# Eight PSUM banks as one pool, with a new timetable, in a planned attention and feed-forward kernel

## The chip, the cores and the metric

One core of one Trainium2 chip runs the kernel. The metric is the device time of one execution in microseconds (us). The kernel before took 1055.06 us, the median of 3 runs (1053.43 to 1055.85).

## The reference, cut to what matters

The input is 16 sequences of 256 tokens by 128 features, float32. It is layer-normalised, and two branches run on the result; their outputs and the input are added.

```python
x = L0_attn_input                       # (16, 256, 128)
xn = layernorm(x)
# branch a: causal attention, 16 heads of 8, rotary embedding on the input of q and k
# branch b: two layers, each: shift_token -> wqkv -> l2norm(q), l2norm(k), rotary ->
#           local attention, 8 heads of 64, window 64 -> wo, residual ->
#           shift_token -> layernorm -> a * gelu(g) with 341 hidden units -> residual
out = x + attn(xn) + two_layers(xn)
```

## The kernel before, in words

**Turns.** The 16 sequences are taken two at a time: eight turns `i` of 512 tokens, which are four tiles of 128. Each turn consists of named steps with a number `k`: `proj_qk` and `proj_v` k = 0 to 7 (tiles 0 to 3 of layer 0, then of layer 1 of branch b), `scores`, `exps`, `normalise`, `turn_lo`, `turn_hi`, `values` k = 0 to 19 (0 to 11 are branch a, 12 to 15 layer 0 and 16 to 19 layer 1 of branch b), `up` k = 0 to 5 (three per layer), and so on.

**Timetable.** `TIMES` gives every step a due time within its turn, and `PERIOD` is the distance between turns. For each engine all steps of all turns are sorted by `i * PERIOD + time`, and the engine runs them in that order. So the numbers set only the order on each engine (and, below, the choice of a bank); when a step really starts is settled by semaphores. Steps of turn i+1 stand between those of turn i. A step of the next turn is written here with a mark, as `proj_qk0'`.

**Who does what.** PE (TensorE): every product and every transpose. ACT (ScalarE): `square`, `guess`, `exps` (4 or 8 activations with a sum each), `gelu`, the evacuations `evac_v`, `evac_q`, `evac_lo` and others. DVE (VectorE): `sums`, `sines`, `cosines`, `maxima`, `invert`, `evac_k`, `evac_hi`, `evac_ob`, `hid`, `norm_h`, `add_down` and others. POOL (GpSimd): `clamp`, `newton`, `add_sines`, `scale`, `normalise`, `rotate`, `residual`.

**Two chains matter here.** A tile of branch b goes `proj_qk` (PE), `square` (ACT), `sums`, `sines`, `cosines` (DVE), `add_sines`, `clamp`, `newton`, `scale` (POOL, L480 to L499), `turn_k` and `turn_q` (PE, L930), `evac_k` (DVE) and `evac_q` (ACT), `scores` (PE). A block of attention goes `scores` (PE), `maxima` (DVE, L767), `exps` (ACT, L591), `invert` (DVE, L780), `normalise` (POOL, L506), `turn_lo` and `turn_hi` (PE, L990), `evac_lo` and `evac_hi`, `values` (PE, L1014 or L1024).

**PSUM.** `scores`, `proj_qk` and `up` need two banks (`DOUBLES`). The kernel has two tensors of two banks for them (`double0`, `double1`) and four of one bank for everything else (`single0` to `single3`). The plan gives each step, in the order of PE, the bank of its kind that the timetable says is free first. `take` makes PE wait until the bank's last holder has been emptied. All `emptied` semaphores start one higher, through one increment each on POOL at the start.

Of the kernel before, what the change touches and what calls it, by code (L numbers as in the profile page):

```python
# [79 lines left out]
PERIOD = 16232  # L80
TIMES = {
    "load": (0,),
    "stats": (326,),
    "guess_x": (1060,),
    "unit_x": (1562,),
    "residual": (18531,),
    "rotate": (1664,),
    "turn_x": (1706,),
    "evac_x": (1794,),
    "turn_rx": (4694,),  # L90
    "evac_rx": (5066,),
    "q_a": (9530,),
    "k_a": (8431,),
    "evac_qa": (9580,),
    "v_a": (12560,),
    "evac_va": (13482,),
    "mask_k": (8480, 9233, 10473, 10923),
    "proj_qk": (4269, 5080, 6419, 8465, 18249, 18549, 19219, 19922),
    "proj_v": (5481, 9333, 9738, 10163, 18704, 19256, 19949, 20448),
    "square": (4338, 5746, 6722, 8957, 18257, 18765, 19282, 19937),  # L100
    "sines": (4621, 6164, 7556, 9680, 18510, 18835, 19700, 20094),
    "cosines": (4653, 6566, 8351, 10413, 18756, 18940, 19756, 20354),
    "evac_v": (6293, 9466, 10475, 10731, 18800, 19791, 20035, 20613),
    "sums": (4941, 5835, 8588, 9548, 18469, 18946, 19596, 20357),
    "add_sines": (5719, 7260, 9061, 11778, 18787, 19667, 20137, 21265),
    "scale": (6267, 9176, 10793, 12556, 18952, 19820, 20271, 21410),
    "clamp": (5904, 6870, 9855, 9991, 18651, 18976, 19695, 20624),
    "guess": (5991, 7902, 9968, 10101, 18662, 19522, 19853, 20674),
    "newton": (6085, 8849, 10018, 12470, 18670, 19689, 20125, 20756),
    "turn_k": (7329, 9657, 11539, 12616, 19285, 20156, 20533, 21434),  # L110
    "turn_q": (7501, 11553, 11673, 13117, 19763, 20223, 20660, 21678),
    "evac_k": (8028, 10003, 12261, 13014, 19491, 20487, 20742, 21657),
    "evac_q": (8228, 11627, 12040, 13149, 19899, 20415, 20885, 21797),
    "scores": (11242, 11748, 14150, 14666, 14763, 15182, 15363, 15429, 16237, 16716, 17176, 18871, 8386, 12805, 13336,
        13732, 19951, 20565, 21182, 21899),
    "maxima": (11663, 12714, 14298, 14704, 15043, 15288, 15415, 15955, 16524, 16886, 17320, 19170, 8413, 12834, 13487,
        14037, 20245, 20856, 21253, 22263),
    "exps": (12478, 13121, 14510, 14731, 15248, 15386, 15740, 15986, 16959, 17310, 17424, 19685, 8954, 13402, 13548,
        14132, 20565, 21009, 21704, 22271),
    "invert": (12798, 13213, 14748, 15260, 15467, 15858, 16122, 16631, 17115, 17535, 17743, 19925, 9248, 13725, 14107,  # L120
        14528, 20696, 21324, 22058, 22499),
    "normalise": (12799, 13751, 14904, 15390, 15833, 16150, 16684, 17281, 17314, 18161, 18336, 20454, 9895, 13768,
        14452, 14530, 20719, 21629, 22224, 23423),
    "turn_lo": (13276, 13754, 15579, 15649, 16132, 16767, 17211, 17941, 18295, 18326, 19858, 20650, 10625, 13804,
        14557, 14808, 20749, 22020, 22483, 23727),
    "turn_hi": (13691, 13847, 15666, 15724, 16487, 17081, 17278, 18182, 18879, 19050, 20264, 20720, 11707, 14126,
        14958, 15045, 21386, 22188, 23475, 23754),
    "evac_lo": (13538, 14096, 15649, 16409, 16600, 16981, 17924, 18418, 18844, 19028, 20121, 20830, 10809, 14272,
        14670, 15177, 21033, 22051, 22484, 23889),
    "evac_hi": (13786, 14151, 15932, 16129, 16982, 17287, 17874, 18404, 19258, 19314, 20616, 21060, 12047, 14339,  # L130
        15087, 15203, 21971, 22325, 23479, 24021),
    "values": (14163, 14196, 16557, 16631, 17307, 18171, 18579, 18764, 19557, 19718, 20927, 21268, 12513, 14679, 15239,
        15283, 22226, 22424, 23927, 24131),
    "evac_oa": (14676, 16724, 18295, 19020, 19734, 21461),
    "evac_ob": (12825, 14888, 15380, 15642, 23035, 23345, 24453, 24487),
    "proj_a": (22115,),
    "add_att": (22370,),
    "wo": (15899, 24671),
    "add_wo": (16221, 24895),
    "centre": (16318, 25091),  # L140
    "copy_h": (16557, 25661),
    "var": (16780, 25783),
    "guess_h": (17157, 25884),
    "newton_h": (17234, 26062),
    "spread": (17303, 26201),
    "norm_h": (17500, 26402),
    "up": (17693, 17699, 17854, 26646, 26712, 27157),
    "gelu": (17839, 17903, 17932, 26844, 27039, 27509),
    "hid": (17839, 18019, 18083, 26857, 27423, 27894),
    "down": (18110, 29649),  # L150
    "add_down": (18184, 30388),
    "final": (31344,),
    "final_add": (31893,),
    "store": (46433,),
# [90 lines left out]
def program(nc, x, wq, wk, wv, wo_a, bo, wqkv, qs, ks, wo, lg, lb, w1, b1, w2, b2, consts, out):  # L245
# [4 lines left out]
    with ExitStack() as ctx:  # L250
# [83 lines left out]
        bank = {name: ctx.enter_context(nc.psum_tensor("ps_" + name, [P, 1024 if "double" in name else 512], F32))  # L334
                for name in BANKS}

        filled = {n: sem("filled_" + n) for n in BANKS}
        emptied = {n: sem("emptied_" + n) for n in BANKS}

# [768 lines left out]
```

## Time and profile before

| | before |
|---|---|
| median of 3 runs | 1055.06 us |
| the profiled execution, its own time | 1052.88 us |
| its span, first to last instruction | 1051.0 us |
| mean granted TensorE clock | 0.986 |
| PE busy | 998.7 us |
| DVE, ACT, POOL busy | 809.0, 789.2, 690.6 us |
| instructions | 29693 |

The profiled execution stands 2.18 us under the median. Its span leaves out 1.88 us around the first and the last instruction. PE is busy for 95% of the span, so the question for every stretch is whether PE sets its length or waits for another engine there.

### The profile page before, as it was taken

How to read it: one execution, taken by the hardware profiler on the slowest of the kernel's cores; microseconds unless marked ns; L12 is line 12 of the kernel's file. 1: busy time of each engine (PE TensorE's matmuls, PEld its weight loads, DVE VectorE, ACT ScalarE, POOL GpSimd, SP SyncE). 2: the span in 40 equal slices, each digit the busy share in tenths (PEclk: the TensorE clock that was granted, in tenths of full speed). 3: DMA queues.
4: the chain of work that ended last, by engine and by line, in shares of the span. 5: the costliest groups of instructions: out<-in, count | busy, mean ns of one | idle time of the engine just before them, and what ended most of it. 6: DMA issues, size and time to landing. Idle time of an engine off the chain costs nothing.

```text
span 1051.0 us, 29693 instructions
## 1 busy us (share of the span) xinstructions
PE 998.7 (95%) x10972; PEld 636.2 (61%) x10972; DVE 809.0 (77%) x1360; ACT 789.2 (75%) x2810; POOL 690.6 (66%) x683
## 2 busy tenths in 40 slices
PE   4999999999999999999999999999999999999986
PEld 2565566656666565765757556665666656576462
DVE  5776987868877788778887698786897778876842
ACT  3686768878688686976778786887868868697651
POOL 5765885569755797458955688556975579745650
PEclk9899999999999999999999999999999999999988
DMA  6000000000000000000000000000000000000000
GB/s 195 2 2 1 2 1 2 13 2 1 2 12 12 1 2 2 12 12 2 2 2 20 4 1 2 2 22 2 2 2 12 12 2 2 2 13 2 1 2 21
DMA packets 14936, 10.69 MB, mean 10 GB/s; under 512 B 3490, under 2 KB 14028, under 8 KB 14796
## 3 DMA queue, kind: packets, MB, share of 16 engines
q1 hardware_dynamic: 10572, 6.70, 2.2%
q10 hardware_dynamic: 4224, 2.10, 0.7%
q8 instruction: 91, 1.49, 0.6%
q14 instruction: 49, 0.40, 0.1%
HBM read 6.70 MB, written 2.10 MB: 8 GB/s over the span
## 4 chain that ended last, share of the span: by engine, by line
PE 65%; DVE 13%; ACT 10%; issue 7%; POOL 5%; POOLq 0%; DVEq 0%
PE ps_single L990 9%; PE ps_double L1067 8%; PE ps_double L917 8%; ACT PROB L591 7%; PE ps_double L963 7%; PE ps_single L1041 5%; PE ps_single L1074 4%; DVE NMAX L767 4%; DVE AN L745 3%; PE ps_single L930 3%; PE ps_double L953 3%; PE ps_single L1024 3%; PE ps_single L1014 2%; PE ps_single L923 2%; ACT SQ L553 2%
## 5 line engine op out<-in xcount | busy, mean ns | idle before, releaser
L591 ACT ACTIVATE PROB<-ps_double,NMAX 128x128 f32<-128x128 f32 (+1 forms) x1024 | 388.0, 417 | 55.9 <-DVE NMAX L767 50.2
L506 POOL TENSOR_TENSOR PROB<-PROB,RSUM 128x1024 f32<-128x1024 f32 x160 | 302.2, 1895 | 193.2 <-DVE RSUM L780 193.2
L591 ACT ACTIVATION_READ_ACCUMULATOR PROB<-ps_double,NMAX 128x1 f32 x1024 | 236.1, 231 | 0.0
L767 DVE TENSOR_REDUCE NMAX<-ps_double 128x8 f32<-128x1024 f32 (+1 forms) x160 | 195.0, 1218 | 49.1 <-PE ps_double L963 26.0
L990 PE MATMUL ps_single<-CONST,PROB 128*128 128x128 f32 x1280 | 186.3, 279 | 1.5 <-POOL PROB L506 1.2
L990 PEld LDWEIGHTS ps_single<-CONST,PROB 128*128 128x128 f32 x1280 | 144.7, 142 | 57.0 <-issue 45.2
L480 POOL TENSOR_TENSOR AN<-AN,T 128x1024 f32<-128x1024 f32 x64 | 151.4, 2365 | 24.3 <-DVE AN L745 24.3
L917 PE MATMUL ps_double<-WQKV,H 128*128 128x512 f32 x256 | 127.7, 622 | 13.5 <-DVE H L849 3.6
L499 POOL TENSOR_TENSOR AN<-AN,NN 128x1024 f32<-128x1024 f32 x64 | 121.7, 1902 | 5.3
L598 ACT ACTIVATE PT<-ps_single 128x512 f32<-128x512 f32 x160 | 97.4, 614 | 34.4 <-PE ps_single L990 34.3
L775 DVE COPY PT<-ps_single 128x512 f32<-128x512 f32 x160 | 107.8, 682 | 19.3 <-PE ps_single L990 17.3
L553 ACT ACTIVATE SQ<-ps_double 128x1024 f32<-128x1024 f32 x64 | 65.7, 1027 | 75.2 <-PE ps_double L917 72.0
L963 PE MATMUL ps_double<-KMA,QA 64*64 64x256 f32 (+1 forms) x1536 | 100.4, 343 | 0.0
L752 DVE TENSOR_REDUCE NN<-SQ 128x16 f32<-128x1024 f32 x64 | 77.1, 1205 | 25.9 <-ACT SQ L553 25.9
L1067 PE MATMUL ps_double<-HC,W 128*128 128x512 f32 (+1 forms) x192 | 91.7, 615 | 2.8 <-DVE HC L829 2.5
L737 DVE TENSOR_TENSOR T<-ps_double,SIN_B 128x512 f32<-128x512 f32 x128 | 82.0, 681 | 7.1 <-issue 5.5
L917 PEld LDWEIGHTS ps_double<-WQKV,H 128*128 128x128 f32 x256 | 45.6, 195 | 64.6 <-issue 56.9
L930 PE MATMUL ps_single<-CONST,AN 128*128 128x128 f32 x512 | 74.5, 279 | 8.3 <-POOL AN L499 8.2
L745 DVE TENSOR_TENSOR AN<-ps_double,COS_B 128x1024 f32<-128x1024 f32 x64 | 77.4, 1209 | 0.0
L930 PEld LDWEIGHTS ps_single<-CONST,AN 128*128 128x128 f32 x512 | 58.3, 143 | 25.6 <-POOL AN L499 15.4
L1024 PEld LDWEIGHTS ps_single<-PT,VB 128*64 128x64 f32 x1536 | 60.4, 137 | 12.9 <-issue 12.0
L1024 PE MATMUL ps_single<-PT,VB 128*64 128x64 f32 (+1 forms) x1536 | 67.7, 242 | 0.0
(119 smaller groups left out, 1600.9 us busy)
## 6 DMA issues: line engine op xcount, KB each, us to landing
X<-in_L_attn_input SPq DMA_DIRECT2D x8, 256.0 KB, 2.8
out<-OUT ACTq DMA_DIRECT2D x8, 256.0 KB, 2.2
WQKV<-in_L_ffn_wqkv SPq DMA_DIRECT2D x2, 768.0 KB, 6.0
W<-in_L_ffn_w SPq DMA_DIRECT2D x2, 341.0 KB
KMA<-in_constants SPq DMA_DIRECT2D x1, 640.0 KB, 5.8
WO<-in_L_ffn_wo SPq DMA_DIRECT2D x2, 256.0 KB
CONST<-in_constants SPq DMA_DIRECT2D x1, 324.0 KB, 3.2
W<-in_L_ffn_w SPq DMA_DIRECT2D x4, 64.0 KB
```

The source lines that it names most:

```text
L480: pool.tensor_tensor(an, an, T2[:, tile_slot(i, k) % 2, :], ALU.add).then_inc(rotated, 1)
L499: pool.tensor_tensor(an, an, NN[:, tile_slot(i, k) % 4, 6, :, None].to_broadcast([P, 2 * HB, DB]), ALU.mult).then_inc(qk_ready, 1)
L506: pool.tensor_tensor(p, p, RSUM[:, r, 0:2 * heads, None].to_broadcast([P, 2 * heads, 1024 // (2 * heads)]), ALU.mult).then_inc(shares_read ...
L591: ins = act.activation(p, b[:, c], ACT.Exp, bias=NMAX[:, r % 4, one], accum_out=SUM[:, r % 4, one])
L745: dve.tensor_tensor(AN[:, tile_slot(i, k) % 3, :].rearrange("p (s h d) -> p s h d", s=2, d=DB), b[:, :].rearrange("p (s h d) -> p s h d", ...
L767: dve.tensor_reduce(NMAX[:, double_slot(i, k) % 4, 0:2 * heads], b[:, :].rearrange("p (h k) -> p h k", h=2 * heads), AX_X, ALU.max, negate ...
L917: ins = pe.matmul(b[:, n * INNER:(n + 1) * INNER], h, WQKV[:, k // TILES, n * INNER:(n + 1) * INNER], start=True, stop=True)
L930: ins = pe.transpose(b[:, c * P:(c + 1) * P], AN[:, tile_slot(i, k) % 3, n:n + P], IDENT)
L963: ins = pe.matmul(banks[half][out_rows, two, block], QA[rows, i % 2, t * P + 64 * q:t * P + 64 * q + 64], KMA[rows, h0 + two.start:h0 + tw ...
L990: ins = pe.transpose(b[:, n * P:(n + 1) * P], p[:, n * P:(n + 1) * P], IDENT)
L1024: ins = pe.matmul(b[DB * half:DB * half + DB, q], vb[:, v, f:f + DB], pt[:, half, q], start=True, stop=True, tile_position=(0, DB * half))
L1067: ins = pe.matmul(b[0:m, g * N:(g + 1) * N], W1[:, layer, g * HID + h0:g * HID + h0 + m], HC_[:, :], start=True, stop=True)
```

## The change

The eight banks become one pool. A step of `DOUBLES` takes an aligned pair, the pair whose later half the timetable frees first. Any other step takes one bank: first a free one whose neighbour is held, then a free one whose neighbour is free too, then the one that is free soonest. PE now waits for each different last holder of what it takes, none to two of them. The increments at the start are gone. All due times are new, and `PERIOD` is 16321 in place of 16232.

```diff
-DOUBLE_BANKS, SINGLE_BANKS = ("double0", "double1"), ("single0", "single1", "single2", "single3")
-BANKS = DOUBLE_BANKS + SINGLE_BANKS
+BANKS = 8
 DOUBLES = ("scores", "proj_qk", "up")
...
-            bank = min(DOUBLE_BANKS if name in DOUBLES else SINGLE_BANKS, key=lambda n: free_from[n])
-            free_from[bank] = i * PERIOD + emptied_at(name, k)
-            count[bank] += 1
-            fills[bank] += name != "values"
-            self.turn[key] = (bank, count[bank], fills[bank])
+            n = self.pair_of_banks(free_from) if name in DOUBLES else self.one_bank(free_from, i * PERIOD + TIMES[name][k])
+            taken = range(n, n + (2 if name in DOUBLES else 1))
+            after = sorted({last[m] for m in taken} - {None})
+            count[n] += 1
+            fills[n] += name != "values"
+            self.turn[key] = (n, after, count[n], fills[n])
+            for m in taken:
+                free_from[m], last[m] = i * PERIOD + emptied_at(name, k), (n, count[n])
+
+    def pair_of_banks(free_from):
+        return min(range(0, BANKS, 2), key=lambda n: max(free_from[n:n + 2]))
+
+    def one_bank(free_from, now):
+        return min(range(BANKS), key=lambda n: (2 if free_from[n] > now else free_from[n ^ 1] <= now, free_from[n]))
...
         def take(e, name, i, k=0):
-            n, count, _fills = plan.turn[name, i, k]
+            for n, count in plan.turn[name, i, k][1]:
+                e.wait_ge(emptied[n], count)
+            return bank(name, i, k)
...
         def _(pool):
-            for n in BANKS:
-                pool.sem_inc(emptied[n], 1)
```

The new due times change the order on every engine a little. One turn in the steady state, on PE, from `proj_qk4` (layer 1) on; t stands for a `turn_` step, `'` for the next turn:

```
before  proj_qk4 t_lo8 t_lo9 proj_qk5 values6 proj_v4 values7 scores11 t_hi8 t_hi9 proj_qk6 proj_v5 t_k4
        values8 values9 t_q4 t_lo10 proj_qk7 proj_v6 scores16 t_k5 t_q5 t_hi10 proj_v7 proj_qk0' t_k6
        scores17 t_lo11 t_q6 t_hi11 t_lo16 t_rx' values10 scores18 values11 proj_qk1' t_hi16 t_k7 t_q7
        proj_v0' scores19 t_lo17 proj_a t_hi17 values16 values17 t_lo18 proj_qk2' t_hi18 t_k0' t_lo19 t_q0'
after   proj_qk4 t_x' proj_v4 t_lo8 proj_qk5 t_lo9 values6 values7 scores11 proj_v5 proj_qk6 t_hi8 t_k4
        proj_v6 t_q4 t_hi9 values8 scores16 proj_qk7 t_k5 t_q5 values9 t_lo10 proj_qk0' t_hi10 scores17
        t_k6 t_q6 t_lo11 values10 scores18 proj_v7 t_hi11 t_rx' proj_qk1' t_lo16 values11 t_k7 t_hi16 t_q7
        t_lo17 t_hi17 scores19 values16 values17 t_lo18 proj_v0' t_hi18 proj_a proj_qk2' q_a' t_k0' t_lo19
```

And from `scores0` to `turn_lo15`, where `` ` `` marks the turn before:

```
before PE   scores0 t_k2 t_q1 t_q2 t_hi12 scores1 values12 v_a t_k3 scores13 t_q3 t_lo0 scores14 down1` t_hi0
            scores15 t_lo1 t_lo13 t_hi1 t_hi13 scores2 values0 values1 t_lo14 scores3 values13 scores4 t_lo15
after PE    scores0 t_k2 t_hi12 t_q2 scores1 scores13 values12 down1` t_k3 v_a scores14 t_q3 t_lo0 final`
            t_hi0 t_lo1 scores15 scores2 t_hi1 t_lo13 scores3 values0 values1 scores4 t_lo14 t_hi13 t_lo15
before ACT  evac_v2 gelu3` evac_v3 gelu4` evac_lo12 gelu5` evac_q1 evac_q2 exps0 exps1 evac_q3 exps13
            evac_lo0 exps14 store` evac_lo1 exps15
after ACT   evac_lo12 gelu4` evac_v2 evac_v3 evac_q1 gelu5` gelu3` guess3 evac_q2 exps0 exps1 exps13
            evac_q3 exps14 evac_lo0 evac_lo1 exps15
before DVE  ... maxima15 invert14 evac_hi1 add_down1` maxima2 evac_hi13 invert15
after DVE   ... evac_va evac_hi0 invert13 final_add` maxima15 invert14 evac_hi1 maxima2 invert15
```

POOL keeps the same work between `add_sines4` and `normalise19`, but `normalise16` goes from ahead of `newton7` to behind `add_sines7`, `clamp1'` from ahead of `normalise19` to behind it, and `residual` from behind `normalise10` to ahead of `clamp3`. Late in a turn PE now runs `up4 up5 up3` in place of `up3 up4 up5`, and ACT and DVE follow.

## Rows read from the trace of the kernel before

**Rows 1.** The page: busy time of each engine, and one group (busy, mean ns).
```profile
PE 998.7 (95%) x10972; PEld 636.2 (61%) x10972; DVE 809.0 (77%) x1360; ACT 789.2 (75%) x2810; POOL 690.6 (66%) x683
...
L1024 PE MATMUL ps_single<-PT,VB 128*64 128x64 f32 (+1 forms) x1536 | 67.7, 242 | 0.0
```

**Rows 2.** Windows: length, busy PE, PEld, DVE, ACT, POOL, clock, DMA.
```profile
402.00:527.00 125.00, 122.55 (x1371) 78.13 (x1370) 100.49 (x168) 98.52 (x351) 86.07 (x85) 1.00 0.02 6
...
484.00:524.20 40.20, 38.80 (x500) 26.85 (x492) 36.12 (x53) 32.69 (x111) 38.06 (x41) 1.00 0.01 2
477.39:520.86 43.47, 42.07 (x482) 27.05 (x482) 37.20 (x53) 34.33 (x112) 37.60 (x44) 1.00 0.01 2
520.86:602.05 81.19, 80.16 (x886) 51.05 (x886) 63.14 (x116) 64.17 (x240) 48.00 (x42) 1.00 0.03 8
419.62:442.71 23.09, 22.97 (x387) 16.75 (x386) 17.29 (x29) 22.35 (x101) 10.71 (x7) 1.00 0.05 15
...
422.90:440.10 17.20, 17.20 (x298) 12.52 (x290) 13.10 (x22) 16.82 (x88) 7.59 (x4) 1.00 0.06 18
```

**Rows 3.** Waits of PE, 402 to 526.6 us: total, times, longest.
```profile
PE ps_double L917 <- DVE AN L745: 0.5, 1, 0.5
PE ps_double L917 <- ACT PROB L591: 0.4, 1, 0.4
```

**Rows 4.** Timeline of PE in turn 3: start, length, line, shape, count.
```profile
477.39 1.98 PE L917 MATMUL ps_double<-WQKV,H 128*128 128x512 f32 x4 [0.45 <-DVE H L849]
...
488.28 1.02 PE L923 MATMUL ps_single<-WQKV,H 128*128 128x512 f32 x2
489.14 0.60 PE L930 MATMUL ps_single<-CONST,AN 128*128 128x128 f32 x4
...
491.17 0.60 PE L990 MATMUL ps_single<-CONST,PROB 128*128 128x128 f32 x4
491.91 1.96 PE L917 MATMUL ps_double<-WQKV,H 128*128 128x512 f32 x4
...
497.23 1.02 PE L923 MATMUL ps_single<-WQKV,H 128*128 128x512 f32 x2
498.71 1.96 PE L917 MATMUL ps_double<-WQKV,H 128*128 128x512 f32 x4 [0.45 <-DVE AN L745]
...
513.02 0.66 PE L990 MATMUL ps_single<-CONST,PROB 128*128 128x128 f32 x4
513.51 1.06 PE L1032 MATMUL ps_single<-WAT,OA 128*128 128x128 f32 x8
```

**Rows 5.** Timeline of POOL: start, turn 3, last turn.
```profile
1.26 0.10 POOL L449 MEMSET MEAN<- 128x1 f32 x1 [0.84 <-POOLq L1095]
...
509.11 1.90 POOL L506 TENSOR_TENSOR PROB<-PROB,RSUM 128x1024 f32<-128x1024 f32 x1
...
518.91 1.90 POOL L506 TENSOR_TENSOR PROB<-PROB,RSUM 128x1024 f32<-128x1024 f32 x1
...
1007.59 1.90 POOL L506 TENSOR_TENSOR PROB<-PROB,RSUM 128x1024 f32<-128x1024 f32 x1
```

**Rows 6.** Timeline of ACT and DVE in turn 3, and of DVE at the end.
```profile
438.72 0.63 ACT L598 ACTIVATE PT<-ps_single 128x512 f32<-128x512 f32 x1
...
440.14 0.20 DVE L780 RECIPROCAL RSUM<-SUM 128x8 f32<-128x8 f32 x1
...
1043.47 0.75 DVE L838 SCALAR_TENSOR_TENSOR HIDT<-ps_double,B,GEL 85x512 f32<-85x512 f32 x1 [0.95 <-ACT GEL L621]
```

**Rows 7.** Timeline of PE: first turn and last turn.
```profile
27.14 1.97 PE L930 MATMUL ps_single<-CONST,AN 128*128 128x128 f32 x8 [4.44 <-POOL AN L499]
...
1007.69 1.09 PE L930 MATMUL ps_single<-CONST,AN 128*128 128x128 f32 x8 [1.76 <-POOL AN L499]
1009.53 0.64 PE L953 MATMUL ps_double<-MASKS,IDENT_B 64*64 64x512 bf16 x4 [0.74 <-ACT QB L576]
...
1042.49 2.90 PE L1074 MATMUL ps_single<-HIDT,W 128*128 128x512 f32 x6
```

More of the change, by code:

```diff
@@ L74, in shape_constants @@
     return at, np.ascontiguousarray(np.concatenate([a for _, a in parts], 1).astype(f))
-PERIOD = 16232
+PERIOD = 16321
 TIMES = {
     "load": (0,),
[L83 to L154, printed above, removed]
@@ new lines @@
+    "stats": (2492,),
+    "guess_x": (3050,),
+    "unit_x": (3620,),
+    "residual": (13293,),
+    "rotate": (3942,),
+    "turn_x": (4292,),
+    "evac_x": (4537,),
+    "turn_rx": (7690,),
+    "evac_rx": (8042,),
+    "q_a": (9481,),
+    "k_a": (10420,),
+    "evac_qa": (10116,),
+    "v_a": (15411,),
+    "evac_va": (15872,),
+    "mask_k": (11276, 11477, 11738, 12249),
+    "proj_qk": (6648, 7731, 9428, 11250, 20580, 20934, 21394, 22679),
+    "proj_v": (9040, 11657, 11917, 12855, 20697, 21334, 21787, 23655),
@@ new lines @@
+    "wo": (18551, 27158),
+    "add_wo": (18713, 27609),
+    "centre": (18753, 27622),
+    "copy_h": (18836, 28039),
+    "var": (18919, 28206),
+    "guess_h": (19048, 28397),
+    "newton_h": (19216, 28493),
+    "spread": (19357, 28579),
+    "norm_h": (19478, 28620),
+    "up": (19838, 20126, 19984, 29710, 29178, 29186),
+    "gelu": (19960, 20418, 20290, 30468, 29217, 29988),
+    "hid": (20307, 20437, 20342, 30743, 29509, 30222),
+    "down": (20459, 31513),
+    "add_down": (20577, 31900),
@@ L155 @@
+    "final": (31927,),
+    "final_add": (32530,),
+    "store": (32852,),
 }
@@ L223, in __init__ @@
         self.turn = {}
-        count, fills, free_from = dict.fromkeys(BANKS, 0), dict.fromkeys(BANKS, 0), dict.fromkeys(BANKS, -1)
+        count, fills, free_from, last = [0] * BANKS, [0] * BANKS, [-10 ** 9] * BANKS, [None] * BANKS
         for key in self.steps["tensor"]:
@@ L332, in program @@
         IDENT = table("ident")
[L334 to L338, printed above, removed]
+        two_banks = [ctx.enter_context(nc.psum_tensor(f"ps{n}", [P, 1024], F32)) for n in range(BANKS // 2)]
+        filled = [sem(f"filled{n}") for n in range(BANKS)]
+        emptied = [sem(f"emptied{n}") for n in range(BANKS)]
         x_loaded = [sem("x_loaded0"), sem("x_loaded1")]
@@ L584, in _ @@
                         full(act, "turn_hi", *old)
-                    b = bank[plan.turn["scores", i, k][0]]
+                    b = bank("scores", i, k)
                     for half in range(2):
@@ L782, in _ @@
                     u, part = divmod(k, 3)
-                    b = bank[plan.turn["values", i, 2 * k][0]]
+                    b = bank("values", i, 2 * k)
                     o = OA[:, i % 2, tokens(2 * u + (part > 0))]
@@ L797, in _ @@
                         full(dve, "wo", i - 1, layer)
-                    b = bank[plan.turn["values", i, A_DOUBLES + k][0]]
+                    b = bank("values", i, A_DOUBLES + k)
                     dve.tensor_copy(OB[:, layer, :, tokens(t)], by_tile(b[:, :])).then_inc(
@@ L1003, in _ @@
                         take(pe, "values", i, k)
-                    b, pt = bank[plan.turn["values", i, k if opens_output(k) else k - 1][0]], PT[:, double_slot(i, k) % 2]
+                    b, pt = bank("values", i, k if opens_output(k) else k - 1), PT[:, double_slot(i, k) % 2]
                     if kind == "a":
```

61 lines of the change are left out of this document (51 added, 10 removed).

## The prediction

> **What bounds the kernel now.** The page comes first: PE is busy for 998.7 of 1051.0 us and no other engine for more than 809.0 [rows 1]. A reader could stop at "PE-bound", but a new order cannot shorten PE's work, only its pauses, so I looked for where PE sets the pace. The windows [rows 2] answer that. In the steady state a turn lasts 43.47 + 81.19 = 124.66 us, from one `proj_qk4` to the next (477.39 to 602.05). I cut it at the steps where PE waits for somebody, and three stretches with different bounds appear.
>
> A, `proj_qk4` to `turn_lo19`, 43.47 us. POOL is busy for 38.06 of the 40.20 us from 484.00 to 524.20; the rest are short gaps between its instructions. It works off four tiles of layer 1, two of the next turn and five `normalise` without a real pause. PE reaches `turn_lo19` at 520.86, just as `normalise19` ends (518.91 + 1.90) [rows 5]. POOL sets the length.
>
> C, `scores0` to `turn_lo15`, 23.09 us. ACT is busy for 16.82 of 17.20 us [rows 2]: five long `exps` and the evacuations between them. It leaves `exps15` at about 438.8, but `invert15` runs on DVE only at 440.14 [rows 6], because `add_down`, `maxima2` and `evac_hi13` stand ahead of it; then `normalise15` takes 1.90, and PE goes on at 442.71.
>
> B, `turn_lo19` to the next turn's `scores0`, and D, `turn_lo15` to `proj_qk4`: together 81.19 - 23.09 = 58.10 us, B 23.4 and D 34.7. Here PE runs nearly without a pause (80.16 of 81.19 over B, C and D) and sets the length.
>
> Where does PE wait for a bank? The list of waits shows 0.5 us for `cosines` and 0.4 for `exps` in front of L917 [rows 3], but the timeline shows more, since the weight load behind a wait cannot be hidden. A `proj_v` is followed by the next step after 0.86 us (488.28 to 489.14), the one ahead of `proj_qk0'` after 1.48 (497.23 to 498.71): 0.62 lost. `turn_lo10` is followed after 0.74 (491.17 to 491.91) where a transposing step takes 0.44 to 0.49 (513.02 to 513.51): 0.25 to 0.30 lost [rows 4]. With `proj_qk6` like that one and `proj_qk2'` like `proj_qk0'`, 1.8 us a turn stand in A, all for a pair of banks. `scores4` and `scores7` lose another 0.4 in C and D.
>
> **The change part by part.** *The bank waits.* In the new plan each pair that a `proj_qk` of A takes was left earlier: `proj_qk0'` takes the banks of `turn_k5` and `turn_q5`, `proj_qk6` those of `turn_lo8` and `turn_lo9`. But the 1.8 us of A are not on the path: POOL sets A. What counts there is what POOL does. The sum of its work from `add_sines4` to `scale7` is the same (the swap of `normalise16` lies inside), so `turn_k7` comes as before, near 32 us after `proj_qk4`. Then comes something new: `turn_lo17` now stands ahead of `scores19`, and it needs `normalise17`, which POOL starts at 509.11 and ends at 511.0, 33.6 after 477.39, with the handover 33.7 [rows 5]. From there to `turn_lo19` the old order took 520.86 - 513.02 = 7.84 with 0.8 of waits in it; the new one has the same steps without these waits, plus `scores19` (1.35), `proj_v0'` (0.86) and `q_a'` (0.86): 10.1, and 0.2 for `normalise18`. A becomes 44.0 to 44.1, plus 0.6. In return A now hides `turn_x'` (0.44) and `q_a'` (0.86), 1.3 us of PE's work that stood in B and D, and `normalise19` is ready before it is asked for (0.25 sooner, `clamp1'` having gone behind it).
>
> *B* loses `q_a` (0.86) and gains `turn_q1` (0.44), and `up3` takes again the pair of `up4`, 3.4 us after it, which `hid4` has hardly left: I add 0.1. Minus 0.3.
>
> *C.* ACT does the same from `exps0` to `exps15`. `exps0` comes later: `gelu3`, the table load and `guess3` now stand closer ahead of it; I put it at 3.6 us behind `scores0` in place of 3.3. But `add_down` is out of DVE's way and `maxima2` is done while ACT works, so the 1.3 us between `exps15` and `invert15` shrink to 0.1. 23.09 + 0.3 - 1.2 = 22.2, minus 0.9. PE loses `turn_q1` and `values13` here and gains `final`, 1.0 less in sum (`values13` is 1.06: 67.7 us over 64 steps [rows 1]), so it still fits.
>
> *D* gains `values13` (1.06) and loses `final` and `turn_x'` (0.88): plus 0.2. The wait for `scores7`'s pair (0.2) goes, and `turn_lo7` now stands between `down0` and `proj_qk4`, which waits 0.45 for `add_down` [rows 4]: minus 0.4. Minus 0.4.
>
> A turn changes by 0.6 - 0.3 - 0.9 - 0.4 = -1.0 us, seven times -7.0.
>
> *Start.* POOL is idle for 0.84 us ahead of L449 [rows 5], in which the program's own start and seven increments lie. Six go: at most 0.7, I take 0.45. PE then waits 4.44 us ahead of `turn_k0` [rows 7], and `q_a` now stands in that hole: -0.86. C and D of turn 0 give another -1.2. Sum -2.5.
>
> *End.* In the last turn nothing hides a late step. `scores19` starts at 1009.53, 1.84 after `turn_k7` [rows 7]; now it stands behind `turn_lo17`, which needs the `normalise17` that ends at 1007.59 + 1.90 [rows 5]: 1010.5, plus 0.95. `down1` starts at 1042.49 on `hid3`, while `hid5` ends at 1044.22 [rows 6, 7], so its first two thirds (1.7 us) run under `hid5`. In the new order `hid3` is the last, and `down1` begins with it: plus 1.7. Sum +2.65.
>
> *The second wait.* Followed through the timetable, 145 of the 272 steps that take a pair wait for two holders, not one. No row shows this very wait. The nearest two are far apart: `proj_a` waits for six outputs and a bank and still follows its neighbour after 0.49 [rows 4], so seven waits that are met already cost nothing; and POOL's increments are at most 0.84/7 = 0.12 each [rows 5], 17 us for 145. I take nothing, since these waits are PE's own, like those of `proj_a`; a pair freed late is counted above. The Trainium skill, Advanced Engine Details and Errata, section Network/Comms, gives 50 to 100 ns for a sequencer's read of a semaphore. By that figure the 145 would be an estimated 7 to 15 us and the sum no gain at all; the row with seven waits in 0.49 us speaks against it.
>
> The sum is -7.0 - 2.5 + 2.65 = -6.9 us, 1052.88 to 1046.0 for the profiled execution, which stands 2.18 under the median; against the median of the runs it is 1055.06 - 6.9 = 1048.2 us.
>
> **The rivals.** *First, the full gain.* The bank waits vanish and POOL does not hold A back, for instance because `add_sines4` starts sooner. Then a turn gains 2.2 us and the whole 15.4 in place of 7.0: 1040. For it: all the waits named are for pairs. Against it: `normalise19` meets PE within 0.1 us. The Trainium skill, Perfetto Trace Analysis, section Optimizing Tensor Performance, says that independent groups of matmuls should rotate through different banks so that one's evacuation overlaps the next; that is this rival, and in A the trace does not bear it out.
>
> *Second, slower: ACT comes late into C.* Everything from `exps0` to `exps15` hangs on its start. If `scores1`, `scores2` or `scores13` get their pairs late (`scores2` takes the bank that `final_add` empties, behind `evac_hi0` on DVE), or `guess3` waits for a `clamp3` behind `residual` on POOL, then `exps15` is late by as much, in every turn. It decides once `exps0` begins more than 4.6 us after `scores0`; at 5.6 us C is 24.2, a turn gets 1.0 longer, turn 0 loses 2.0 of its gain, and 7.0 - 0.5 + 2.65 makes 1064. `exps0` starts 3.3 behind `scores0` now (419.62 to 422.90). For it: ACT has 0.38 us to spare in 17.20 [rows 2].
>
> *Third, slower by the second wait*, at half its upper bound: 1048.2 + 8.5 = 1057.
>
> *Fourth, no change*: A grows by 1.2 rather than 0.6 and C shrinks by 0.5, so that a turn gives nothing, and start and end cancel: 1055.
>
> **How the numbers follow.** A measurement of this kernel can tell 0.2%, 2.1 us, from no change. Chances: the sum above 0.43, own range 1044 to 1052; full gain 0.18; ACT late 0.19; second wait 0.05; no change 0.15. The time is that of the likeliest, 1048. The range goes from the full gain, 1040, to 1060 on the side of the second rival; I leave 1 in 10 out on either side. Faster 0.60, same 0.16, slower 0.24.
>
> **What would show it.** The distance of two `proj_qk4` is 123.7 us. `turn_lo17`, not `turn_lo19`, waits for POOL. `scores0` to `turn_lo15` takes 22.2. PE's L917 waits neither for `cosines` nor `exps` by more than 0.1 a turn. In the last turn `down1` waits for `hid3`. I am wrong if A grows by over 1.5, if `exps0` starts over 4.6 us behind `scores0`, or if PE shows gaps ahead of L953 and L917 whose holders had long been emptied.

## The result and the profile after

The changed kernel takes 1039.18 us (median of four executions, 1038.51 to 1039.62), the kernel before beside it 1054.24 (1053.34 to 1055.85). The ratio is 0.9855, 95% interval 0.9838 to 0.9872: 15.1 us faster. I forecast 1048.0 with a range of 1040 to 1060, so the sign was right and the gain more than twice what I gave; the time lies 0.8 us below the range. The profiled execution took 1038.51 us with a span of 1036.6; all numbers below are of its trace, where a line number of before has grown by 13.

The page after, busy time by engine and the two groups of waits that the change is about (the columns as before):

```profile
PE 987.4 (95%) x10972; PEld 635.2 (61%) x10972; DVE 815.3 (79%) x1360; ACT 790.0 (76%) x2810; POOL 690.9 (67%) x683
...
L930 PE MATMUL ps<-WQKV,H 128*128 128x512 f32 x256 | 123.7, 606 | 2.6 <-ACT H L549 1.8
...
L966 PE MATMUL ps<-MASKS,IDENT_B 64*64 64x512 bf16 (+1 forms) x640 | 61.0, 356 | 9.5 <-ACT PROB L604 4.4
```

PE executes the same 10972 matmuls as in [rows 1] but is busy for 11.3 us less. In a steady turn at full clock it is 0.75 us less (42.07 + 80.16 before, 42.50 + 78.98 after), so some of what was waiting must have stood as busy time in this view; that makes 5.2 us in seven turns, and the rest lies at the two ends, where the clock differs (below). The windows of turn 3 answer to [rows 2]: A, the rest of the turn, C.

```profile
469.09:512.75 43.66, 42.50 (x489) 28.08 (x489) 37.31 (x54) 35.94 (x115) 38.76 (x44) 1.00 0.01 2
512.75:592.08 79.33, 78.98 (x883) 50.30 (x881) 63.88 (x115) 62.67 (x237) 47.04 (x42) 1.00 0.03 9
536.04:557.84 21.80, 21.47 (x356) 15.97 (x356) 16.99 (x28) 21.40 (x99) 12.26 (x10) 1.00 0.09 27
```

The waits of PE in the same turn answer to [rows 3] (total, times, longest). The waits for a `proj_qk` pair (L930 now) are gone:

```profile
PE ps L966 <- ACT PROB L604: 0.6, 2, 0.3
PE ps L966 <- ACT QB L589: 0.4, 1, 0.4
```

Two `proj_qk4` lie 122.98 to 123.01 us apart in all seven turns; before it was 124.66 to 124.68 in five of them, 124.93 and 124.24 in the last two. Cut at the same steps as in the prediction:

| stretch | before | after | change | forecast |
|---|---|---|---|---|
| A, `proj_qk4` to `turn_lo19` | 43.47 | 43.67 | +0.20 | +0.6 |
| B, `turn_lo19` to `scores0` | 23.43 | 23.28 | -0.15 | -0.3 |
| C, `scores0` to `turn_lo15` | 23.09 | 21.80 | -1.29 | -0.9 |
| D, `turn_lo15` to `proj_qk4` | 34.68 | 34.25 | -0.43 | -0.4 |
| turn | 124.66 | 123.00 | -1.66 | -1.0 |
| seven turns | | | -11.6 | -7.0 |
| start, up to the first `proj_qk4` | 103.39 | 100.09 | -3.3 | -2.5 |
| end, from the last `proj_qk4` | 75.1 | 75.6 | +0.5 | +2.65 |

PE in A after (answers to [rows 4]; start, length, line, shape, count). 502.54 is `turn_lo17` with `turn_hi17`, 503.56 the mask of `scores19`, 509.74 `proj_qk2'`, 511.45 `q_a'`, 512.75 `turn_lo19`:

```profile
502.54 1.09 PE L1003 MATMUL ps<-CONST,PROB 128*128 128x128 f32 x8
503.56 0.41 PE L966 MATMUL ps<-MASKS,IDENT_B 64*64 64x512 bf16 x4
...
508.84 1.06 PE L1045 MATMUL ps<-WAT,OA 128*128 128x128 f32 x8
509.74 1.88 PE L930 MATMUL ps<-WQKV,H 128*128 128x512 f32 x4
511.45 1.02 PE L917 MATMUL ps<-RXT,WAT 128*128 128x512 f32 x2
512.31 0.60 PE L943 MATMUL ps<-CONST,AN 128*128 128x128 f32 x4
512.75 0.60 PE L1003 MATMUL ps<-CONST,PROB 128*128 128x128 f32 x4
```

From `turn_lo17` to `turn_lo19` PE needs 10.21 us; I had worked out 10.1, and 0.2 for `normalise18`. POOL hands over `normalise17` at 502.5, and `normalise19` no longer decides (its end at 511.97, `turn_lo19` at 512.75). POOL in that stretch (answers to [rows 5]):

```profile
494.53 2.37 POOL L493 TENSOR_TENSOR AN<-AN,T 128x1024 f32<-128x1024 f32 x1
496.86 1.91 POOL L519 TENSOR_TENSOR PROB<-PROB,RSUM 128x1024 f32<-128x1024 f32 x1
498.71 1.91 POOL L512 TENSOR_TENSOR AN<-AN,NN 128x1024 f32<-128x1024 f32 x1
500.57 1.91 POOL L519 TENSOR_TENSOR PROB<-PROB,RSUM 128x1024 f32<-128x1024 f32 x1
...
510.07 1.90 POOL L519 TENSOR_TENSOR PROB<-PROB,RSUM 128x1024 f32<-128x1024 f32 x1
```

The end of C on DVE and POOL (answers to [rows 6]). 553.39 is `maxima2`, 555.43 `invert15`, 555.71 `normalise15`:

```profile
553.39 1.21 DVE L780 TENSOR_REDUCE NMAX<-ps 128x4 f32<-128x1024 f32 x1
555.43 0.20 DVE L793 RECIPROCAL RSUM<-SUM 128x8 f32<-128x8 f32 x1 [0.82 <-ACT PROB L604]
...
555.71 1.90 POOL L519 TENSOR_TENSOR PROB<-PROB,RSUM 128x1024 f32<-128x1024 f32 x1 [1.28 <-DVE RSUM L793]
```

DVE now stands idle for 0.82 us until `exps15` ends, where before it was busy with `add_down`, `maxima2` and `evac_hi13` until 1.28 us after the end of `exps15`. That is the 1.3 us.

The last turn (answers to [rows 7]):

```profile
1003.41 1.09 PE L1003 MATMUL ps<-CONST,PROB 128*128 128x128 f32 x8 [2.62 <-POOL PROB L519]
...
1019.63 6.86 PE L1080 MATMUL ps<-HC,W 128*128 128x512 f32 x12 [0.78 <-DVE HC L842]
...
1028.19 2.82 PE L1087 MATMUL ps<-HIDT,W 128*128 128x512 f32 x6 [1.71 <-DVE HIDT L851]
```

`down1` does wait, for the last of its inputs. `turn_lo19` and `turn_hi19` wait 2.62 us for POOL; in the kernel before PE came there so late that they waited 0.42.

### The profile page after: what moved, and what is told of

Read it like the earlier page. It is cut to its first block, busy times and chain, and to the rows that moved or that the text cites. A ratio compares the mean times of both kernels' runs of the same rounds, so it can differ in the third digit from the quotient of the medians.

```text
span 1036.6 us, 29730 instructions
## 1 busy us (share of the span) xinstructions
PE 987.4 (95%) x10972; PEld 635.2 (61%) x10972; DVE 815.3 (79%) x1360; ACT 790.0 (76%) x2810; POOL 690.9 (67%) x683
## 4 chain that ended last, share of the span: by engine, by line
PE 60%; POOL 21%; ACT 8%; issue 6%; DVE 4%; POOLq 0%; ACTq 0%; DVEq 0%
PE ps L1003 9%; PE ps L1080 8%; POOL AN L493 6%; POOL AN L512 6%; POOL PROB L519 6%; PE ps L976 6%; PE ps L1054 6%; ACT PROB L604 5%; PE ps L1037 5%; PE ps L930 4%; PE ps L1087 4%; PE ps L936 3%; PE ps L966 3%; PE ps L943 2%; PE ps L1072 2%
## 5 line engine op out<-in xcount | busy, mean ns | idle before, releaser
L604 ACT ACTIVATE PROB<-ps,NMAX 128x128 f32<-128x128 f32 (+1 forms) x1024 | 388.4, 435 | 52.5 <-DVE NMAX L780 51.7
L604 ACT ACTIVATION_READ_ACCUMULATOR PROB<-ps,NMAX 128x1 f32 x1024 | 252.7, 248 | 0.0
L780 DVE TENSOR_REDUCE NMAX<-ps 128x8 f32<-128x1024 f32 (+1 forms) x160 | 194.1, 1217 | 25.2 <-PE ps L976 12.0
L1003 PE MATMUL ps<-CONST,PROB 128*128 128x128 f32 x1280 | 186.1, 277 | 8.9 <-POOL PROB L519 5.6
L1003 PEld LDWEIGHTS ps<-CONST,PROB 128*128 128x128 f32 x1280 | 143.7, 141 | 71.4 <-issue 57.4
L930 PE MATMUL ps<-WQKV,H 128*128 128x512 f32 x256 | 123.7, 606 | 2.6 <-ACT H L549 1.8
L788 DVE COPY PT<-ps 128x512 f32<-128x512 f32 x160 | 108.0, 679 | 17.6 <-PE ps L1003 15.8
L611 ACT ACTIVATE PT<-ps 128x512 f32<-128x512 f32 x160 | 93.5, 625 | 35.4 <-PE ps L1003 23.5
L976 PE MATMUL ps<-KMA,QA 64*64 64x256 f32 (+1 forms) x1536 | 100.4, 343 | 0.0
L1080 PE MATMUL ps<-HC,W 128*128 128x512 f32 (+1 forms) x192 | 88.8, 606 | 0.8 <-DVE HC L842 0.8
L930 PEld LDWEIGHTS ps<-WQKV,H 128*128 128x128 f32 x256 | 45.5, 193 | 46.2 <-issue 42.1
L936 PE MATMUL ps<-WQKV,H 128*128 128x512 f32 x128 | 68.1, 613 | 1.6 <-ACT PT L611 0.8
```

The costliest lines, as they stand in the source:

```text
L604: ins = act.activation(p, b[:, c], ACT.Exp, bias=NMAX[:, r % 4, one], accum_out=SUM[:, r % 4, one])
L780: dve.tensor_reduce(NMAX[:, double_slot(i, k) % 4, 0:2 * heads], b[:, :].rearrange("p (h k) -> p h k", h=2 * heads), AX_X, ALU.max, negate ...
L788: dve.tensor_copy(PT[:, double_slot(i, k) % 2, 1, :], b[:, :]).then_inc(empties("turn_hi", i, k), 1)
L930: ins = pe.matmul(b[:, n * INNER:(n + 1) * INNER], h, WQKV[:, k // TILES, n * INNER:(n + 1) * INNER], start=True, stop=True)
L936: pe.matmul(b[:, :], h, WQKV[:, k // TILES, 2 * INNER:3 * INNER], start=True, stop=True).then_inc(fills("proj_v", i, k), 1)
L976: ins = pe.matmul(banks[half][out_rows, two, block], QA[rows, i % 2, t * P + 64 * q:t * P + 64 * q + 64], KMA[rows, h0 + two.start:h0 + tw ...
```

## The experiments

"The changed kernel" in the comparisons below is the run above, 1039.18 us; it was not run again beside the experiments. The kernel before was, and took 1053.04 to 1053.60 us there, where it took 1054.24 above. A difference of about 1 us between two medians therefore shows nothing by itself, and the distances inside the traces decide.

**1. The timetable alone.** The kernel before, with two double and four single banks, and the new PERIOD and TIMES.

```diff
-PERIOD = 16232
+PERIOD = 16321
-    "stats": (326,),
+    "stats": (2492,),
...
```

> The kernel before with nothing changed but PERIOD and TIMES: the new timetable on the old layout, two double banks and four single ones taken in turn. Theory: the new order lives on pairs that the old layout has not free. I followed the double and single banks of the old layout through the new order with the ends of exps, cosines and hid that the trace of the changed kernel shows: in a steady turn six takes come 2.65, 2.47, 2.37, 2.28, 2.07 and 1.68 us before their bank is empty (scores13, proj_qk0 of the next turn, proj_qk6, scores3, scores18, scores4). If about half of that sum of 13.5 us reaches the path, a turn is 129 to 130 us in place of 123.0 and the whole 1080 to 1110, slower than the kernel before. Rival: the gain is the order's (add_down out of the way of invert15, q_a in the first hole, turn_q1 and turn_x moved), and the pool adds little: 1039 to 1046.

Measured: 1241.33 us, ratio 1.1777 (1.1745 to 1.181), 188 us slower. A turn lasts 147 to 151 us. The waits of PE in one turn, 560.92 to 708.79:

```profile
PE ps_double L953 <- ACT PROB L591: 6.3, 3, 2.4
PE ps_double L953 <- DVE AN L745: 3.2, 2, 2.3
PE ps_double L917 <- DVE AN L745: 2.5, 1, 2.5
PE ps_double L917 <- ACT PROB L591: 2.5, 1, 2.5
PE ps_double L1067 <- DVE HIDT L838: 1.4, 1, 1.4
PE ps_double L953 <- DVE HIDT L838: 1.3, 1, 1.3
```

All six are waits for a pair, 17.2 us of the 24.9 by which this turn of 147.9 is longer than one of the changed kernel. Going through the turn step by step, `proj_qk6` lost 2.7, `proj_qk0'` 2.6, `scores18` 2.2, `scores13` 2.8, `scores3` 2.5 and `scores6` 1.7 us, each with its bank left 0.14 to 0.15 us earlier. Five of the six places were those expected; the sixth was `scores6`, not `scores4`. My halving of the sum was wrong: these six lost 14.5 us where the takes were 13.5 us early. Another 10 us that I had not foreseen came at other steps, singles and pairs, among them `scores0` (1.4), `up1` (1.6) and `proj_v3'` (1.0). The rival, that the gain is the order's, is out: this order needs four pairs.

**2. The pool alone.** The changed kernel with the old PERIOD and TIMES.

```diff
-PERIOD = 16321
+PERIOD = 16232
-    "stats": (2492,),
+    "stats": (326,),
...
```

> The changed kernel with PERIOD and TIMES of the kernel before: the pool of eight banks under the old order. Theory: the pair waits of the old order (1.8 us in A, 0.4 in C and D) go, but those of A were not on the path, and the pool hands a few single steps a bank that is still held: by the ends in the trace of before turn_q4 comes 2.4 us, turn_lo10 1.6, values0 1.2 and scores14 0.9 us before their bank is empty. A turn gets 0.5 to 2 us longer: 1056 to 1068. Rival 1, the pool alone removes waits: a turn gets 0.4 to 2.2 us shorter, 1037 to 1050. Rival 2, the second wait costs: both this kernel and the one with doubled waits get slower by the same price for each wait.

Measured: 1116.58 us, ratio 1.0599 (1.0583 to 1.0614), 63 us slower and far more than I gave; a turn lasts 132.5 to 134.1 us. The first four waits of PE in 506.61 to 640.55:

```profile
PE ps L943 <- DVE OA L802: 1.4, 1, 1.4
PE ps L1027 <- ACT PROB L604: 1.3, 1, 1.3
PE ps L1027 <- DVE KB L772: 1.0, 1, 1.0
PE ps L1045 <- ACT PT L611: 0.8, 1, 0.8
```

None is for a pair: `turn_q4` waits for the bank of `values8`, `values0` for one of the pair of `scores15`, `values8` for `turn_k4`, `proj_a` for `turn_lo17`. `turn_q4` and `values0` were expected, `turn_lo10` and `scores14` were expected and did not wait like this. The four are 4.5 of the 9.3 us by which this turn is longer than one of the kernel before; the rest was not followed step by step. The hand-out goes by the due times of the timetable, and where these stray from the real ends it gives a single step a bank that is still held. The old layout, with the singles apart from the pairs, did not have these meetings. So neither part gives anything alone: the pool costs 8 to 9 us a turn, the timetable 23 to 26, and together they take 1.66 off. How much of the gain of the pair belongs to which part is no sensible question here.

**3. `invert15` late.** The changed kernel, `invert15` behind `maxima3` on DVE.

```diff
-        16846, 23125, 23936, 24787, 25877),
+        17240, 23125, 23936, 24787, 25877),
```

> The changed kernel with one step of DVE moved: invert15 runs behind maxima3, no longer ahead of it. Theory: C is the chain exps15, invert15, normalise15, turn_lo15, and its gain came from DVE being free when exps15 ends. maxima3 waits for scores3 and takes 1.21 us, so invert15 starts 1.3 to 1.5 us later; C grows from 21.8 to 23.1 to 23.3, a turn from 123.0 to 124.3, the whole by 9 to 12 us to 1048 to 1051. Rival: C is PE's or ACT's own work and invert15 has cover: 1039 to 1041, C stays at 21.8.

Measured: 1047.32 us, ratio 0.9943 (0.9928 to 0.9958), 8.1 above the changed kernel. `invert15` starts 1.26 us later (20.66 behind `scores0`, 19.40 before the edit), C grows to 22.89, a turn to 124.0 to 124.2; A and B stay. PE now waits ahead of `turn_lo15`:

```profile
563.19 1.53 PE L1003 MATMUL ps<-CONST,PROB 128*128 128x128 f32 x12 [0.93 <-POOL PROB L519]
```

The mechanism of C is shown, 1.09 us for 1.26; the total came 0.7 us below my range. It is the largest single term of the gain: the delay of this one reciprocal of 0.20 us costs 1.1 us in each turn, 7 to 8 of the 15 us.

**4. Every bank wait twice.**

```diff
             for n, count in plan.turn[name, i, k][1]:
-                e.wait_ge(emptied[n], count)
+                for _again in range(2):
+                    e.wait_ge(emptied[n], count)
```

> The changed kernel with every wait for a bank's last holder issued twice; the second one is always met. That is 1171 waits more on TensorE, eight times the 145 that the change adds. Theory: a met wait is read while earlier matmuls still run and costs nothing that counts: 1039 to 1042, and distance of two proj_qk4 123.0 to 123.3. Rival, the second wait has a price on the path: at 50 ns for each it would be 1098, at 0.12 us 1180; anything above 1045 would mean that the 145 waits of the change cost over 0.7 us.

Measured: 1046.88 us, ratio 0.9937 (0.9923 to 0.9952), 7.7 above the changed kernel. Both my theory (nothing) and the rival's prices are off: a met wait, one whose semaphore already stands high enough, costs something, but little. The turn grows from 123.00 to 123.79 on average for 146 waits more. Of these 23 stand in B, which grows by 0.28 us (23.28 to 23.56), and 39 in D, which grows by about 0.32 (34.25 to 34.54 to 34.70): 8 to 12 ns each where PE sets the pace. C, with 30, stays at 21.80, where ACT sets the pace; A, with 55, grows by 0 to 0.56 us from turn to turn, 0.15 on average. The rest of the 7.7 us is in the start: D of the first turn is 2.05 longer, and the granted clock from 60 to 100 us was 0.91 there (0.96 in the changed kernel). Of the 18 second waits a turn that the change adds, 7 stand in B and D; at 10 ns they cost 0.07 us a turn, about 0.5 us in all, and all 145 at 12 ns would be 1.7. The 50 to 100 ns of the Trainium skill, Advanced Engine Details and Errata, section Network/Comms, are not what a met wait costs in this instruction stream.

**5. The parts of `down` in the order in which they come.**

```diff
-                    for c, (h0, m) in enumerate(HC):
+                    for n, c in enumerate((1, 2, 0) if k else (0, 2, 1)):
+                        m = HC[c][1]
                         taken(pe, "up", i, k * len(HC) + c)
-                        ... start=c == 0, stop=c == len(HC) - 1)
+                        ... start=n == 0, stop=n == len(HC) - 1)
```

> The changed kernel with the three parts of down taken in the order in which the timetable makes them: 1, 2, 0 in layer 1 and 0, 2, 1 in layer 0, no longer 0, 1, 2. Theory: in the last turn down1 stands idle until hid3, which is the last of its three inputs; with hid3 as the last part, the two others (0.86 us each) run under gelu3 and hid3. The end gets 1.6 to 1.9 us shorter, 1037.3 to 1037.7, and a turn in the middle stays at 123.0, since down1 stands there 7 us behind up3. Rival: add_down or DVE sets the end, 1039.

Measured: 1037.52 us, ratio 0.9857 (0.9834 to 0.988), 1.7 below the changed kernel's median; but the ratio to the kernel before beside it is that of the changed kernel (0.9855), so the times show no gain and the trace must decide. In it:

```profile
1026.82 2.91 PE L1088 MATMUL ps<-HIDT,W 128*128 128x512 f32 x6
...
1027.79 0.75 DVE L851 SCALAR_TENSOR_TENSOR HIDT<-ps,B,GEL 128x512 f32<-128x512 f32 x1 [0.96 <-ACT GEL L634]
...
1032.03 0.69 DVE L868 TENSOR_TENSOR OUT<-ps,X 128x512 f32<-128x512 f32 x1 [0.75 <-PE ps L1094]
```

`down` now starts before `hid3`. From the end of `hid3` to `final_add` it takes 1032.03 - 1028.54 = 3.49 us, in the changed kernel 1033.31 - 1028.05 = 5.26. That is 1.77 us less, and it is the +1.7 of my end term, shown at this place.

**6. PE kept busy in two pauses of the last turn, kernel before.**

```diff
                 elif name in ("turn_k", "turn_q"):
-                    pe.wait_ge(qk_ready, nth("scale", i, k))
                     b = take(pe, name, i, k)
+                    if name == "turn_k" and i == turns - 1 and k in (6, 7):
+                        busy(b, 256, 256, 256)
+                    pe.wait_ge(qk_ready, nth("scale", i, k))
```

`busy` issues a matmul of the given columns on any input; the step overwrites its result.

> The kernel before with three matmuls of 128x256 more in front of turn_k6 and of turn_k7 in the last turn alone, written to the bank that the step overwrites, while TensorE would wait for POOL (1.5 and 1.8 us). Theory: what kept scores19 to turn_lo19 long in the last turn was TensorE's clock after these pauses (0.73 and 0.50 in the two stretches of 4 us from 1007), not a wait. With the pauses filled the granted clock stays at 1.00 there, scores19 to turn_lo19 shrinks from 9.5 to 8.2 to 8.7 us, and the span by 0.8 to 1.6 us. Rival: the clock falls all the same, or the stretch was long for another reason: 9.5 stays.

Measured in one execution: 1050.77 us. The stretch in question, 1007 to 1015 us, in the kernel before and, below it, with the pauses filled:

```profile
1007.00:1011.00 4.00, 2.57 (x42) 2.13 (x46) 1.40 (x3) 2.47 (x13) 3.62 (x3) 0.73 0.00 0
1011.00:1015.00 4.00, 4.00 (x43) 3.88 (x36) 1.22 (x1) 1.98 (x10) 0.76 (x1) 0.50 0.03 6
```

```profile
1007.00:1011.00 4.00, 3.06 (x66) 2.67 (x67) 1.90 (x4) 1.98 (x11) 3.63 (x3) 1.00 0.01 4
1011.00:1015.00 4.00, 4.00 (x68) 3.75 (x67) 2.32 (x5) 3.54 (x18) 0.29 (x2) 1.00 0.01 2
```

And `turn_lo19` in its timeline:

```profile
1016.91 1.09 PE L996 MATMUL ps_single<-CONST,PROB 128*128 128x128 f32 x8 [1.56 <-POOL PROB L506]
```

The clock stays at the upper of its two levels, 2.4 GHz, and 43 matmuls in 4 us become 68. `scores19` to `turn_lo19` takes 7.88 us in place of 9.48, shorter than the 8.2 to 8.7 expected, and ends in a wait for POOL of 1.56, where the changed kernel waits 2.62. The span falls by 2.1 us, 1.6 of it behind the last `proj_qk4` and 0.5 in the start, which the edit does not touch. So what made this stretch long before was the clock behind PE's pauses at `turn_k6` and `turn_k7`.

**7. POOL late ahead of `normalise17`.**

```diff
                 elif name == "normalise":
+                    if k == 17:
+                        pool.memset(IDLE[:, :], 0.0)
```

> The changed kernel with one instruction more on POOL, a memset of 128x514 (0.53 us in the start of the program) in front of normalise17 in every turn. Theory: POOL still sets A up to turn_lo17, and TensorE from there on: turn_lo17 comes 34.0 behind proj_qk4 in place of 33.45, a turn lasts 123.5, the whole is 1042.5 to 1043.5. Rival, the first of the prediction (POOL does not hold A back, TensorE sets all of it): 1039.2 and 123.0 stay.

Measured: 1045.37 us, ratio 0.9927 (0.9902 to 0.9952). A turn lasts 123.43 to 123.50. POOL and PE in turn 3:

```profile
502.50 0.54 POOL L517 MEMSET IDLE<- 128x514 f32 x1
502.99 1.91 POOL L522 TENSOR_TENSOR PROB<-PROB,RSUM 128x1024 f32<-128x1024 f32 x1
```

```profile
504.95 1.09 PE L1006 MATMUL ps<-CONST,PROB 128*128 128x128 f32 x8 [0.53 <-POOL PROB L522]
```

`turn_lo17` comes 33.90 behind `proj_qk4` (33.45), A lasts 44.12 (43.67), B, C and D stay: 0.45 us of POOL's time become 0.45 us of the turn, so POOL sets A up to `turn_lo17` and the mechanism of my first rival is out. The turns give 3 us of the 6 by which it is slower than the changed kernel. The time is above my range because the start took 0.6 us more and the ups of layer 1 in the last turn 8.49 us (6.86 in the changed kernel), at a granted clock of 0.50.

**8. Everything together.** The changed kernel with the edit of 5 and more matmuls in pauses.

```diff
+                if i == turns - 1 and k == 1:
+                    busy(two_banks[2][:, 512:1024], *{"centre": (512, 128), "var": (256,), "spread": (512,)}.get(name, ()))
+                if (name, i, k) == ("up", turns - 1, 4):
+                    busy(two_banks[2][:, 512:1024], 256)
...
+                    if (name, i, k) == ("turn_k", 0, 0):
+                        busy(b, 512, 512)
```

> The changed kernel with the order of down as in the kernel beside it, and with matmuls whose result is overwritten where TensorE pauses: two of 128x512 in front of turn_k0 of the first turn, and in the last turn 512+128 columns in front of centre, 256 in front of var, 512 in front of spread, 256 in front of up4, all of layer 1. Theory: the low clock behind such pauses costs time at both ends. Without it spread takes 1.1 in place of 2.1 us, the first three parts of the ups lose 1.3 us, and scores12 of the first turn starts at full clock, 1 to 2 us: with the 1.8 of down 1033 to 1036. Rival: filling does not hold the clock up, or the matmuls themselves stand in the way: 1037.4 or more.

Measured: 1034.22 us, ratio 0.9823 (0.9801 to 0.9845), the fastest of all. In the timeline `turn_k0` with `turn_q0` and `k_a` of the first turn, `spread` and the ups of the last:

```profile
26.65 1.09 PE L953 MATMUL ps<-CONST,AN 128*128 128x128 f32 x8
...
29.64 0.70 PE L925 MATMUL ps<-RXT,WAT 128*128 128x512 f32 x1
...
1015.35 1.16 PE L1082 MATMUL ps<-CONST,HRSTD 128*128 128x128 f32 x8 [0.31 <-DVE HRSTD L837]
...
1017.29 5.42 PE L1090 MATMUL ps<-HC,W 128*128 128x512 f32 x12 [0.35 <-DVE HC L842]
```

`spread` takes 1.16 us (2.08 in the changed kernel), the ups 5.42 (6.86), `k_a` starts at 29.64 (31.22). From `wo1` to `final` it is 21.0 in place of 25.15 us, 1.77 of it by the order of `down`. The first `proj_qk4` comes at 98.77 (100.09). A turn stays at 122.97 to 122.99.

**9. `normalise16` back in front of `newton7`.**

```diff
-        16719, 16959, 23710, 24074, 25067, 25971),
+        16719, 16959, 23300, 24074, 25067, 25971),
```

> The changed kernel with normalise16 back in front of newton7, where it ran before the change; on POOL add_sines7 is then followed at once by scale7, which needs its result. Theory: A is 0.4 us shorter than I forecast because the new order puts other work between such pairs: in the rows of POOL a step that needs the one before it starts 0.08 us after its end, one that does not starts 0.04 to 0.05 us before it. With one such pair back turn_k7 and turn_lo17 come 0.10 to 0.15 us later and two proj_qk4 lie 123.1 to 123.15 apart (123.0 now). Rival: POOL's short gaps do not add up to the distance, 123.0 stays.

Measured in one execution: 1040.71 us. `turn_lo17` comes 0.07 to 0.10 us later and two `proj_qk4` lie 123.04 to 123.13 apart, 123.07 on average. `add_sines7` and `scale7` as neighbours:

```profile
496.45 2.36 POOL L493 TENSOR_TENSOR AN<-AN,T 128x1024 f32<-128x1024 f32 x1
498.88 1.90 POOL L512 TENSOR_TENSOR AN<-AN,NN 128x1024 f32<-128x1024 f32 x1
```

`scale7` starts 0.07 us after the end of `add_sines7`; with `normalise16` between them each step started 0.04 to 0.06 before the end of the one ahead. `turn_k7` did not move (31.83), against what I had expected: the effect on `turn_lo17` is there, somewhat smaller than forecast. The distances show it; the single time, 1.5 us above the changed kernel, could not.

**10. ACT late ahead of `exps0`.**

```diff
                 elif name == "guess":
+                    if k == 3:
+                        act.activation(IDLE[:, :], XT[:, :], ACT.Copy)
```

> The changed kernel with one copy of 128x512 more on ACT (0.5 us apart, by the rows) in front of guess3 in every turn. It prices the lateness of exps0 on which my second rival rested. Theory: ACT is busy without a pause from gelu5 to exps15, so exps0 starts 0.5 us later, C grows from 21.8 to 22.2 to 22.3, and a turn lasts 123.4 to 123.5: 1042 to 1043.5. Rival: the wait for maxima0 covers it, C grows by 0.2 or less and the time stays below 1040.5.

Measured: 1042.29 us, ratio 0.9892 (0.9876 to 0.9909). `exps0` starts 3.70 behind `scores0` (3.26), C is 22.10 (21.80), a turn 123.26 to 123.30. ACT in turn 4:

```profile
539.67 0.63 ACT L579 ACTIVATE IDLE<-XT 128x512 f32<-128x512 f32 x1
540.20 0.20 ACT L582 ACTIVATE NN<-NN 128x16 f32<-128x16 f32 x1
540.44 0.31 ACT L584 ACTIVATE NN<-NN,LIFT_C 128x16 f32<-128x16 f32 x1
540.65 0.58 ACT L592 ACTIVATE QB<-ps 128x512 f32<-128x512 f32 x1
541.13 0.36 ACT L607 ACTIVATE PROB<-ps,NMAX 128x128 f32<-128x128 f32 x1
```

Of 0.44 us of lateness 0.30 arrive at the end of C. The chain of my second rival is real; the change did not set it off. The turns give 2.0 us, less than the 0.4 to 0.5 a turn expected; that the time falls into my range is luck, since the start gives another 0.6 and the end, which the edit does not touch, 1.6. The 1.6 us stand behind `turn_lo19` of the last turn, which waits 2.62 us for POOL as in the changed kernel, but is then slower (1.09 us there):

```profile
1005.97 1.81 PE L1006 MATMUL ps<-CONST,PROB 128*128 128x128 f32 x8 [2.62 <-POOL PROB L520]
```

The granted clock from 1006 to 1011 was 0.66; in the changed kernel it was 1.00 from 992 to 1015.

## Why the prediction came out too high

The trace execution got 14.4 us faster where I had summed to 6.9. The miss of 7.5 is 4.6 in the turns, 2.2 at the end, 0.8 at the start. No stretch of the table had the wrong sign. In the turns the mechanisms held and two terms were mis-sized, A and C; at the end a mechanism was missing.

*A, forecast +0.6, measured +0.20.* Right: POOL sets A, now up to `turn_lo17` (experiment 7), and 10.2 us of PE's work follow it. Mis-sized: I took POOL's work as unchanged in length because the same steps are in it. Its short gaps changed: from `add_sines4` to the end of `scale7` it is 25.06 us before and 24.83 after. Before, three `scale` stood directly behind the `add_sines` that they need, now one does (experiment 9 restores one such place and gets 0.08 of it back). So `turn_lo17` came at 33.45, not 33.7, and from there to `turn_lo19` it was 10.21, not 10.1 and 0.2 for `normalise18`. That is 0.4 a turn, 2.8 in all.

*C, forecast -0.9, measured -1.29.* The mechanism, `invert15` free of what stood ahead of it, is shown by experiment 3. Mis-sized: I had `exps0` 0.3 us later behind the table load and `guess3`, and 0.1 of wait left ahead of `invert15`. `exps0` came at 3.26 (3.30 before), although the table load does stand right ahead of it, and `invert15` followed `exps15` at once. 0.4 a turn, 2.7 in all.

*B and D*, forecast -0.3 and -0.4, measured -0.15 and -0.43: B took back 1.0 us in seven turns, and no run here says why.

*End, forecast +2.65, measured +0.47.* Here the mechanism failed, not only a size. Its two terms were right: `scores19` came 0.84 later (0.95), and the last output 1.77 later behind `hid3` (1.7, experiment 5). What I left out is that the durations in the last turn of before were not those of the same instructions elsewhere. I shifted rows that ran at a lowered clock as if their length were fixed. In the profiled execution PE kept its full clock from 992 to 1015 us, `turn_lo19` came at 42.35 behind `proj_qk4` in place of 43.11 (-0.76), in spite of the later `scores19`, `spread` took 2.08 in place of 1.81 (+0.27), the ups 6.86 in place of 7.66 (-0.80), and the wait for `hid3` gave +1.77: +0.48. Experiment 6 shows the first of these in the kernel before, without the change, and `turn_lo19` comes at 42.32 to 42.42 in six other traces of the new order too (42.81 with POOL late). The -0.80 of the ups is not shown to belong to the new order: in traces of that same order they take 6.80 to 8.49. Nor is the full clock behind `turn_lo19`: in experiments 3, 9 and 10 it fell there, and up to `wo1` it took 5.3 to 5.7 us, where the changed kernel took 4.06. By 1.2 to 1.6 us the end in the changed kernel's trace was a favourable one.

*Start, forecast -2.5, measured -3.3.* The increments gave 0.47 (0.45, picked between 0 and 0.7): the first memset starts at 0.79, not at 1.26. `q_a` in the hole gave about 0.45 of the 0.86 by the first `scores0`. C and D of the first turn gave 2.0 (1.2), and `turn_k0` came another 0.38 sooner. The low clock there is shown by experiment 8 to cost time; how much of my 0.8 it explains I have not taken apart.

*The second wait, forecast 0; about 0.5 us, at most 1.7* (experiment 4). The row of `proj_a` that I went by, seven waits within 0.49 us where a neighbour without them takes 0.44 to 0.49, could not show 10 ns a wait.

*The rivals.* The full gain had the better number, 1040, and the wrong mechanism: POOL still holds A, and a turn gained 1.66, not 2.2; that its number came close is luck. ACT late, no change and a costly second wait did not occur.

*The signs that I had named.* `turn_lo17` waits for POOL, L930 waits for neither `cosines` nor `exps`, the last `down1` waits for `hid3`: all seen. The distance of 123.7 and C of 22.2 were not: 123.00 and 21.80.

## What to carry to other kernels

Follow a new order through the old buffers, and the old order through the new ones, with the ends that a trace shows: in experiment 1 five early takes came through whole. It told the sign of both halves of this change beforehand, and it is a lower bound: 13.5 us of early takes became a turn longer by 24.9, and 0.5 to 2 us expected of the pool became 8 to 9. When a sum is made for the start or the end of a kernel, read the granted clock of that stretch first: rows that stand behind a pause can be long by the clock alone (experiments 6 and 8, where overwritten matmuls in the pauses made them shorter), and they must not be shifted as if their length were fixed. A short instruction of an idle engine behind a long one (`invert15`, 0.20 us behind `add_down` and `maxima2`) can be the largest term, and an accumulation should take its parts in the order in which they come.
